# Row means folded into weights, variances by ScalarE, split fp32r products and a new engine order in a language-model tower

## The chip, the cores and the metric

The kernel runs on one core of one Trainium2 chip. The metric is device time in microseconds (us) of the whole program; lower is better.

## The reference

8 x 1024 token ids become rows of 256 numbers, go through one attention-like layer with phases, then through a layer of eight experts. Cut to what matters:

```python
h = token_embedding(x) @ proj * 16                  # 8192 rows of 256
n = layernorm(h)
key, value, query = n @ Wk.T + bk, n @ Wv.T + bv, n @ Wq.T + bq
kp = tanh(key @ Wkp.T + bkp) * phase_scale;  qp = tanh(query @ Wqp.T + bqp) * phase_scale
re, im = cumsum64(value * cos(kp)), cumsum64(value * sin(kp))    # within chunks of 64 rows
r = (re * cos(qp) + im * sin(qp)) / 16
h = h + n + (layernorm(r) * g + b) @ Wo.T + bo
f = layernorm(h)
# experts: each of 8 takes the 1024 best-scoring free rows, in turn
h = h + f + gelu(layernorm(f)[rows_e] @ w1[e] + b1[e]) @ w2[e] + b2[e]
```

A layernorm needs the mean and the variance of each row of 256.

## The kernel before

The 8192 rows are cut into 16 tiles of 512 (`MT`), each of four subs of 128 rows. The front makes h for all tiles, row by row, and stores it in a DRAM scratch; then a search picks each expert's 1024 rows, and the experts gather, multiply and scatter them. Each engine has its own hand-written queue: a loop over iterations u in which the stages of up to five successive tiles stand in a fixed order; semaphores connect the queues.

One tile goes through the front as follows. POOL gathers embedding rows (`gather_rows`, L360). TensorE (PE) transposes them (`embed_T`), ScalarE (ACT) evacuates them (`ev_eT`), PE multiplies by the projection (`embed_project`, L1326) into two PSUM banks that the four subs share in turn. VectorE (DVE) makes mean and variance by bn_stats and bn_aggr (`embed_stats`, L897 and L901), two subs (a pair) at a time; POOL makes scale, shift and scale plus one (`embed_scales`, `embed_plus`, L371 to L388); ACT writes the normalised xhat (`make_xhat`, L552) and DVE the residual r1 (`residual`, L912), after which the bank is free. PE transposes xhat (`memory_T`, L1341), ACT evacuates it to xT (`round_xT`, L560), and PE makes the key, query and value products (`project_kqv`, L1356): six outputs of 128x512, each of two f32 matmuls of 512 columns. ACT takes the tanh, the whole turns, sine, absolute value and cosine; DVE the fraction of a turn (`fraction`, L922), the four `bind` products (L930), two running sums (`sum_chunks`, L935) and the two products and the addition of `retrieve` (L942 to L955). PE transposes the result for the statistics (`retrieved_T`, L1364) and multiplies it by Wo (`mix_out`, L1379). DVE adds the residual (`mix_residual`, L970) and takes statistics of the new row (`mixed_stats`, L973). POOL turns these into the row's four scalars (`row_scalars`, L397 to L421) and the scores (`save_scores`, L423); SP stores the tile's rows with their scalars (`store`, L310). Two buffers of hrow alternate between tiles, and `mix_residual` of tile m waits for the store of tile m-2.

In POOL's loop `row_scalars` and `save_scores` of tile u-3 stand ahead of `embed_scales(u + 1, 0)`, which the next `residual` waits for:

```python
                run(retrieved_scale, u - 2)
                run(gather_rows, u + 2, 0)
                ...
                    run(row_scalars, u - 3)
                    run(save_scores, u - 3)
                run(embed_scales, u + 1, 0)
                run(embed_plus, u + 1, 0)
```

The prologue folds weights: centroids into the projection and Wo (`fold_centre`, `fold_table`, `fold_out`), the attention norm's gain into Wo (`fold_mix`), and the phase matrices into the key and query weights (`fold_keys`, L863 and L1298). In the experts, the up products already split weights and rows into a part rounded to fp32r and the rest, and add three fp32r matmuls for each f32 one (`up`, L1465).

Of the kernel before, what the change touches and what calls it, by code (L numbers as in the profile page):

```python
# [30 lines left out]
ALU = mybir.AluOpType  # L31
# [17 lines left out]
def tower(nc, t):  # L49
# [15 lines left out]
    with ctx:  # L65
# [22 lines left out]
        minus1 = sb("minus1", [P, SUBS])  # L88
# [79 lines left out]
        def sba(name, shape, dt=F32):  # L168
# [3 lines left out]
        proj = sba("proj", [P, 3, CE])  # L172
# [5 lines left out]
        woT, gwo = (raw[:, at + n * KC * CE:at + (n + 1) * KC * CE].rearrange("p (k n) -> p k n", k=KC)  # L178
                    for n in range(2))
        at += 2 * KC * CE  # L180
# [4 lines left out]
        wkqv = sba("wkqv", [P, 3, KC, D])  # L185
        wout = sba("wout", [P, KC, CE])
        bo_bc = sba("bo_bc", [P, D])
        crow = sba("crow", [P, CE])
        erow = sba("erow", [P, 2, SUBS, 344])
        eT = sba("eT", [P, 2, 3 * P])  # L190
        xT = sba("xT", [P, KC, MT])
# [24 lines left out]
        names = """tok_loaded proj_loaded table_loaded wo_loaded woT_loaded keys_loaded wv_loaded consts vec_loaded prep_act prep_dve gained centred table_ready cent_ready out_ready mixed folded mean_psum bias_psum table_psum out_psum mix_psum kbias_psum query_psum key_psum row_ready  # L216
            eT_psum eT_ready h0_psum h0_stats h0_meanvar h0_steps h0_scales h0_plus xhat_ready r1_ready
            xT_psum xT_ready kqv_psum tanh_done turn_whole turn_frac turn_abs sin_ready cos_ready
            bound_ready mem_ready mr_cos mi_sin retrieved
            rT_psum r_stats r_meanvar r_steps r_scale wo_psum h1_ready h1_stats h1_meanvar row_steps row_scales  # L220
# [18 lines left out]
        def run(stage, m, *which):  # L239

            if 0 <= m < NM:
                stage(m, *which)

# [40 lines left out]
        def _(sp):  # L284
# [4 lines left out]
            sp.dma_start(bo_bc[:, :], t["bo"].partition_broadcast(P)).then_inc(S.woT_loaded, 16)  # L289
            for dst, name in ((wq, "wq"), (wqpT, "wqpT"), (wk, "wk"), (wkpT, "wkpT")):  # L290
                sp.dma_start(dst[:, :, :], t[name].rearrange("(k p) n -> p k n", p=P)).then_inc(S.keys_loaded, 16)
            sp.dma_start(wkqv[:, 2], t["wvT"].rearrange("(k p) n -> p k n", p=P)).then_inc(S.wv_loaded, 16)
# [32 lines left out]
        def _(pl):  # L325
# [15 lines left out]
            const(pl.memset(minus1[:, :], -1.0))  # L341
# [29 lines left out]
            def embed_scales(m, pair):  # L371
                a = slice(2 * pair, 2 * pair + 2)
                g = slice(m * SUBS + 2 * pair, m * SUBS + 2 * pair + 2)
                pl.wait_ge(S.h0_meanvar, SUBS * m + 2 * pair + 2)
                base = [0]

                def link(ins):
                    _link(pl, S.h0_steps, 6 * m + 3 * pair, base, ins)
                link(pl.tensor_tensor(sc_e[:, 0, a], mv_e[:, a, 1], eps[:, 0:2], ALU.add))
                pl.tensor_tensor(sc_e[:, 2, a], mv_e[:, a, 0], minus1[:, 0:2], ALU.mult).then_inc(S.h0_steps, 1)  # L380
                base[0] += 1
                link(pw(sc_e[:, 1, a], sc_e[:, 0, a]))
                pl.tensor_tensor(shift[:, g], sc_e[:, 2, a], sc_e[:, 1, a], ALU.mult).then_inc(S.h0_scales, 1)  # L383

            def embed_plus(m, pair):

                a = slice(2 * pair, 2 * pair + 2)
                pl.tensor_tensor(sc_e[:, 3, a], sc_e[:, 1, a], plus1[:, 0:2], ALU.add).then_inc(S.h0_plus, 1)  # L388
# [8 lines left out]
            def row_scalars(m):  # L397

                pl.wait_ge(S.h1_meanvar, SUBS * (m + 1))
                base = [0]  # L400
                b = m % 2
                mean, var = mv_h[:, b, :, 0], mv_h[:, b, :, 1]
                both = hrow[:, b, :, CE:CE + 4:2]
                s_, nms, rs, last = (hrow[:, b, :, CE + n] for n in range(4))
                nm, nmrs = (nm_h[:, n, :] for n in range(2))

                def link(ins):
                    _link(pl, S.row_steps, 5 * m, base, ins)

                def count(ins):  # L410
                    ins.then_inc(S.row_steps, 1)
                    base[0] += 1
                count(pl.tensor_scalar(sc_h[:, :, 0], var, 1.0 + EPS, EPS * EPS, ALU.mult, ALU.add))
                count(pl.tensor_scalar(sc_h[:, :, 1], var, 1.0, EPS, ALU.mult, ALU.add))
                link(pl.tensor_tensor(nm, mean, minus1[:, :], ALU.mult))
                link(pl.tensor_tensor(both, sc_h[:, :, :], neg_half[:, :].unsqueeze(2).broadcast_to([P, SUBS, 2]),
                                      ALU.pow))
                link(pl.tensor_tensor(nmrs, nm, rs, ALU.mult))
                pl.tensor_tensor(nms, nm, s_, ALU.mult)
                pl.tensor_tensor(rs, rs, plus1[:, :], ALU.add)  # L420
                pl.tensor_tensor(last, nmrs, shift[:, m * SUBS:(m + 1) * SUBS], ALU.add).then_inc(S.row_scales, 1)  # L421

            def save_scores(m):  # L423
# [4 lines left out]
                                 hrow[:, b, :, CE:CE + 1].broadcast_to([P, SUBS, E]), ALU.mult  # L428
# [6 lines left out]
            def last_scores(m):  # L435

                pl.wait_ge(S.h1_meanvar, SUBS * (m + 1))
                base = [0]
                b = m % 2
                mean, var = mv_h[:, b, :, 0], mv_h[:, b, :, 1]  # L440
                s_, nms, rs, last = (hrow[:, b, :, CE + n] for n in range(4))
                nm, nmrs = (nm_h[:, n, :] for n in range(2))

                def link(ins):
                    _link(pl, S.row_steps, 5 * m, base, ins)
# [3 lines left out]
                                 hrow[:, b, :, CE:CE + 1].broadcast_to([P, SUBS, E]), ALU.mult  # L449
# [6 lines left out]
                link(pl.tensor_tensor(nm, mean, minus1[:, :], ALU.mult))  # L456
                link(pw(rs, sc_h[:, :, 1]))
                pl.tensor_tensor(nms, nm, s_, ALU.mult)
                pl.tensor_tensor(nmrs, nm, rs, ALU.mult).then_inc(S.row_steps, 1)
                pl.wait_ge(S.row_steps, 5 * m + 6)  # L460
                pl.tensor_tensor(rs, rs, plus1[:, :], ALU.add)
                pl.tensor_tensor(last, nmrs, shift[:, m * SUBS:(m + 1) * SUBS], ALU.add).then_inc(S.row_scales, 1)
# [8 lines left out]
            for u in range(NM + 4):  # L471
                run(gather_rows, u + 1 if u > 0 else -1, 3)
                run(embed_scales, later(u), 1)
                run(embed_plus, later(u), 1)
                run(retrieved_scale, u - 2)
                run(gather_rows, u + 2, 0)
                if u - 3 == NM - 1:
                    last_scores(u - 3)
                else:
                    run(row_scalars, u - 3)  # L480
                    run(save_scores, u - 3)
                run(embed_scales, u + 1, 0)
                run(embed_plus, u + 1, 0)
                run(gather_rows, u + 2, 1)
                run(gather_rows, u + 2, 2)
# [40 lines left out]
        def _(ac):  # L526
# [20 lines left out]

            def make_xhat(m, s):
                ac.wait_ge(S.h0_scales, 2 * m + s // 2 + 1)
                if s == 0:  # L550
                    wait_after(ac, S.xT_psum, 2 * (m - 1))
                ac.activation(xhat[:, m % 2, s, :], embed_bank(m, s)[:, NE:CE], ACT.Identity,  # L552
                              scale=sc_e[:, 1, s:s + 1], bias=shift[:, m * SUBS + s:m * SUBS + s + 1]
                              ).then_inc(S.xhat_ready, 1)

            def round_xT(m, k):
# [3 lines left out]
                ac.activation(xT[:, k, :], banks[3 + k][:, :], ACT.Copy).then_inc(S.xT_ready, 1)  # L560
# [38 lines left out]
            for s in range(SUBS):  # L599
                ev_eT(0, s)  # L600
            for s in range(SUBS):
                make_xhat(0, s)
            for u in range(NM + 3):
                run(ev_eT, later(u), 0)
                run(tanhs, u - 2, 3)
                run(whole_turns, u - 2, 3)
                run(make_xhat, later(u - 1), 2)
                run(make_xhat, later(u - 1), 3)
                run(ev_eT, later(u), 1)
                run(sine, u - 2, 1)  # L610
                run(round_xT, u - 1, 0)
                run(round_xT, u - 1, 1)
                run(ev_eT, later(u), 2)
                run(absolute, u - 2, 1)
                run(cosine, u - 2, 1)
                run(tanhs, u - 1, 0)
                run(ev_eT, later(u), 3)
                run(whole_turns, u - 1, 0)
                run(make_xhat, later(u), 0)
                run(tanhs, u - 1, 1)  # L620
                run(make_xhat, later(u), 1)
                run(whole_turns, u - 1, 1)
                run(tanhs, u - 1, 2)
                run(whole_turns, u - 1, 2)
# [975 lines left out]
```

## Time and profile before

| | us |
|---|---|
| median of 3 runs | 953.61 (951.81 to 953.61) |
| the profiled execution | 958.93 |
| its span, first to last instruction | 957.2 |
| PE / DVE / ACT / POOL busy | 848.2 / 768.0 / 578.3 / 379.3 |
| mean granted TensorE clock, share of full speed | 0.936 |

A row of a timeline gives the start, the length, the engine, the line in the kernel, the operation, output <- inputs, shapes and the count of merged instructions; in brackets, how long the engine sat idle ahead of it and what released it. PE rows overlap at their ends, since matmuls are pipelined, so the cost of one is read from start to start. "bank" is PSUM, "work" a scratch tile of the front, "r" the tile r1.

### The profile page before, as it was taken

What the parts mean: (1) busy time and instruction counts of PE and PEld (TensorE: products, weight loads), DVE (VectorE), ACT (ScalarE), POOL (GpSimd) and SP (SyncE); (2) the same over time, 40 slices, a digit from 0 to 9 for tenths busy, and PEclk for the clock granted to TensorE, in tenths of its full rate; (3) what the DMA queues carried; (4) which work ended last, traced back from release to release, by engine and by line L of the source; (5) the groups of instructions that cost most, each with busy time, mean ns of one, the idle gap of its engine ahead of it and who ended that gap; (6) DMA issues with size and microseconds to landing.
All of it is one profiled execution on the core that took longest, in us unless ns stands there. A gap on an engine that the chain in (4) does not pass through costs nothing.

```text
span 957.2 us, 14768 instructions
## 1 busy us (share of the span) xinstructions
PE 848.2 (89%) x4656; PEld 661.3 (69%) x4656; DVE 768.0 (80%) x1846; ACT 578.3 (60%) x985; POOL 379.3 (40%) x572
## 2 busy tenths in 40 slices
PE   6989999999999999863039999999999999999996
PEld 6656565555555555432038889888889988889996
DVE  2478888888888888898878889898988989888432
ACT  2566666666666666643028485675857667585772
POOL 5344655665555555354030330423324033331431
PEclk9999999999999999996559899999989989998999
DMA  7211121111111111001040130414104041230110
GB/s 210 85 30 29 53 52 52 50 44 47 46 47 35 53 52 44 23 23 67 0 138 1 53 125 2 149 34 131 53 23 150 12 144 40 79 105 12 57 40 34
DMA packets 33807, 58.10 MB, mean 61 GB/s; under 512 B 5614, under 2 KB 25538, under 8 KB 33730
## 3 DMA queue, kind: packets, MB, share of 16 engines
q0 software_dynamic: 9216, 28.06, 10.3%
q1 hardware_dynamic: 23554, 28.47, 9.1%
q8 instruction: 38, 0.62, 0.3%
q10 hardware_dynamic: 960, 0.63, 0.2%
q14 instruction: 39, 0.32, 0.1%
HBM read 40.23 MB, written 16.91 MB: 60 GB/s over the span
## 4 chain that ended last, share of the span: by engine, by line
PE 48%; DVE 4%; issue 1%; DMA 1%; ACT 1%; POOL 0%; POOLq 0%; DVEq 0%; ACTq 0%
PE bank L1465 20%; PE bank L1482 19%; PE bank L1442 5%; PE bank L1332 2%; PE bank L1480 1%; DVE above L1038 1%; DVE cnt L1042 1%; DMA hrow<-h_rows,lists 1%; PE bank L1427 0%; DVE cand L1034 0%; POOL out_rows L502 0%; DVE st_h L897 0%; DVE hrow L970 0%; DVE steps L887 0%; DVE flag L1059 0%
## 5 line engine op out<-in xcount | busy, mean ns | idle before, releaser
L1356 PE MATMUL bank<-xT,wkqv 128*128 128x512 f32 x384 | 179.0, 598 | 2.1 <-ACT xT L560 2.1
L495 POOL DMA_INDIRECT hrow<-h_rows,lists x64 | 67.7, 1058 | 253.9 <-DVE lists L1135 234.3
L1482 PE MATMUL bank<-w2hi,hhi 128*128 128x256 f32 x512 | 148.5, 290 | 0.0
L1482 PE MATMUL bank<-w2lo,hhi 128*128 128x256 f32 x512 | 144.5, 282 | 0.0
L1482 PE MATMUL bank<-w2hi,hlo 128*128 128x256 f32 x512 | 144.5, 282 | 0.0
L710 ACT ACTIVATE hf<-bank,b1s 128x512 f32<-128x512 f32 x128 | 87.6, 684 | 86.1 <-PE bank L1465 49.7
L1326 PE MATMUL bank<-proj,eT 128*128 128x264 f32 (+1 forms) x384 | 100.6, 399 | 24.5 <-DVE r L912 24.3
L502 POOL DMA_INDIRECT out_rows<-xhat,lists x64 | 64.7, 1010 | 121.2 <-DVE xhat L1174 104.5
L1166 DVE TENSOR_TENSOR hlo<-hf,hhi 128x512 fp32r<-128x512 f32 x128 | 87.3, 686 | 29.2 <-ACT hhi L717 28.5
L1356 PEld LDWEIGHTS bank<-xT,wkqv 128*128 128x128 f32 x384 | 68.8, 192 | 60.3 <-issue 56.6
L1326 PEld LDWEIGHTS bank<-proj,eT 128*128 128x128 f32 (+1 forms) x384 | 69.9, 195 | 42.4 <-issue 33.3
L1482 PEld LDWEIGHTS bank<-w2hi,hhi 128*128 128x128 f32 x512 | 97.7, 191 | 1.9
L1482 PEld LDWEIGHTS bank<-w2lo,hhi 128*128 128x128 f32 x512 | 97.8, 191 | 1.3
L1482 PEld LDWEIGHTS bank<-w2hi,hlo 128*128 128x128 f32 x512 | 97.5, 191 | 0.0
L1465 PE MATMUL bank<-nhi,w1hi 128*128 128x512 f32 x256 | 90.9, 438 | 1.3 <-ACT nhi L702 1.2
L1465 PE MATMUL bank<-nhi,w1lo 128*128 128x512 f32 x256 | 85.1, 415 | 0.0
L1465 PE MATMUL bank<-nlo,w1hi 128*128 128x512 f32 x256 | 83.8, 410 | 0.0
L717 ACT ACTIVATE hhi<-hf 128x512 fp32r<-128x512 f32 x128 | 80.0, 625 | 1.9
L363 POOL DMA_INDIRECT erow<-in_table,row_of x64 | 70.3, 1099 | 15.7 <-issue 15.3
L935 DVE TENSOR_TENSOR_SCAN bm<-resets,bm 128x1024 f32<-128x1024 f32 x32 | 72.7, 2273 | 0.0
L1379 PE MATMUL bank<-wout,pr 128*128 128x264 f32 x256 | 67.6, 390 | 0.5 <-DVE hrow L970 0.5
L552 ACT ACTIVATE xhat<-bank,shift,sc_e 128x256 f32<-128x256 f32 x64 | 34.1, 558 | 56.1 <-POOL shift L383 56.1
(195 smaller groups left out, 1820.4 us busy)
## 6 DMA issues: line engine op xcount, KB each, us to landing
h_rows<-hrow SPq DMA_DIRECT2D x16, 520.0 KB, 3.1
w1s<-in_w SPq DMA_DIRECT2D x8, 1024.0 KB, 5.6
w2s<-in_w SPq DMA_DIRECT2D x8, 1024.0 KB, 9.6
erow<-in_table,row_of POOLq DMA_INDIRECT x64, 3.7
b2s<-in_b SPq DMA_DIRECT2D x8, 128.0 KB, 3.5
hrow<-h_rows,lists POOLq DMA_INDIRECT x64, 2.8
out_rows<-xhat,lists POOLq DMA_INDIRECT x64, 2.4
work<-in_proj ACTq DMA_DIRECT2D x1, 340.0 KB, 4.7
```

Of the source, the lines that this page charges most:

```text
L363: pl.indirect_dma_start(erow[:, m % 2, s, 0:W], None, t["table"], bass.IndirectOffsetOnAxis(ap=row_of[:, m * SUBS + s:m * SUBS + s + 1], a ...
L495: pl.indirect_dma_start(grow[:, kb, s, :], None, h1_rows, which).then_inc(g_rows[kb][s], 16)
L502: pl.indirect_dma_start(t["out"], to, orow[:, kb, s, :], None).then_inc(o_stored[kb][s], 16)
L710: ac.activation(hf[:, f % 2, :], banks[f % 2][:, :], ACT.Gelu_apprx_tanh, bias=b1s[:, e % 2, f:f + 1]).then_inc(S.gelu_done, 1)
L717: ac.activation(hhi[:, f, :], hf[:, f % 2, :], ACT.Copy).then_inc(S.hhi_ready, 1)
L935: ve.tensor_tensor_scan(mem[:, n, :], resets[:, :], bound[:, n, :], 0.0, ALU.mult, ALU.add).then_inc(S.mem_ready, 1)
L1166: ve.tensor_tensor(hlo[:, f, :], hf[:, f % 2, :], hhi[:, f, :], ALU.subtract).then_inc(S.hlo_ready, 1)
L1326: x = mm(embed_bank(m, s)[:, 0:CE], eT[0:n, s % 2, k * P:(k + 1) * P], proj[0:n, k, :], start=(k == 0), stop=(k == len(WCH) - 1))
L1356: x = mm(bank[:, :], wkqv[:, w, k, c * P:(c + 1) * P], xT[:, k, :], start=(k == 0), stop=(k == KC - 1))
L1379: x = mm(mix_bank(m, s)[:, 0:CE], ret[:, m % 2, k, s * P:(s + 1) * P], wout[:, k, :], start=(k == 0), stop=(k == KC - 1))
L1465: x = mm(banks[f % 2][:, :], w[:, b, c, f * P:(f + 1) * P], rows[:, c, :], start=(w is w1hi and rows is nhi and c == 0), stop=(rows is nlo ...
L1482: x = mm(banks[2 + s][:, 0:D], h[:, f, a], w[:, f, :], start=False, stop=(f == FC - 1 and n == 2))
```

## The change

Four things, all in the front.

Means. The projection, Wo and bo are centred along their 256 output columns in the prologue (`scale_projection`, `centre_rows`, `centre_outputs`), so the products come out with a row mean of zero, and the row mean itself is a 265th column of both products. It is added back at the end as one scalar per row, `shift`, now copied from PSUM by a one-column copy in `residual`.

Variances. ACT squares each centred row with a sum over the columns as a second output (`embed_square`, `mixed_square`); `embed_stats` and `mixed_stats` on DVE are gone, and POOL's scalar work is shorter. `make_xhat` and the experts' `normalise` are Copy with a scale and no bias.

Products. The key, query and value weights are split into whi (rounded to fp32r) and wlo (the rest) in the prologue, and xT into xhi (ACT) and xlo (`low_xT` on DVE). Each output is six fp32r matmuls of 512 columns instead of two f32 ones.

Order. The loops of all four engines are rewritten; ACT and POOL now run one iteration later in their numbering.

```diff
+            def embed_square(m, s):
+                ac.wait_ge(S.h0_psum, SUBS * m + s + 1)
+                if s == 0:
+                    wait_after(ac, S.xT_psum, 2 * (m - 1))
+                ac.activation(xhat[:, m % 2, s, :], embed_bank(m, s)[:, NE:CE], ACT.Square, scale=1.0 / math.sqrt(D),
+                              accum_out=var_e[:, s:s + 1]).then_inc(S.h0_var, 1)
+            def mixed_square(m, s):
+                ac.wait_ge(S.h1_ready, SUBS * m + s + 1)
+                ac.activation(r1[:, m % 3, s, 0:D], hrow[:, m % 2, s, NE:CE], ACT.Square, scale=1.0 / math.sqrt(D),
+                              accum_out=var_h[:, m % 2, s:s + 1]).then_inc(S.h1_var, 1)
...
+            def split_weights(n, done, source):
+                for k in range(KC):
+                    ve.tensor_copy(whi[:, n, k, :], source(k)).then_inc(S.folded, 1)
+                    ve.wait_ge(S.folded, done + 2 * k + 1)
+                    ve.tensor_tensor(wlo[:, n, k, :], source(k), whi[:, n, k, :], ALU.subtract).then_inc(S.folded, 1)
...
+                ve.tensor_copy(shift[:, m * SUBS + s:m * SUBS + s + 1], embed_bank(m, s)[:, CE:CE + 1])
...
+            def low_xT(m, k):
+                ve.wait_ge(S.xhi_ready, 2 * m + k + 1)
+                if k == 0:
+                    wait_after(ve, S.kqv_psum, 6 * m)
+                ve.tensor_tensor(xlo[:, k, :], banks[3 + k][:, :], xhi[:, k, :], ALU.subtract).then_inc(S.xlo_ready, 1)
...
-                for k in range(KC):
-                    x = mm(bank[:, :], wkqv[:, w, k, c * P:(c + 1) * P], xT[:, k, :], start=(k == 0), stop=(k == KC - 1))
+                for wts in (whi, wlo):                                   # project_high
+                    for k in range(KC):
+                        mm(bank[:, :], wts[:, w, k, c * P:(c + 1) * P], xhi[:, k, :], start=(wts is whi and k == 0),
+                           stop=False)
+                for k in range(KC):                                      # project_low
+                    x = mm(bank[:, :], whi[:, w, k, c * P:(c + 1) * P], xlo[:, k, :], start=False, stop=(k == KC - 1))
```

The new loops, one iteration each, with a=u, b=u-1, c=u-2, d=u-3, e=u-4 for the tiles (ACT's and POOL's renumbered to match the others; X is `make_xhat`, SQe and SQm the two squares, P high and low product together):

```
PE    P(c,3) high(c,4) mix_out(e,2) low(c,4) embed_project(b,2) retrieved_T(d,0) embed_project(b,3) mix_out(e,3)
      embed_T(a,0) retrieved_T(d,1) P(c,5) embed_T(a,1) mix_out(d,0) memory_T(b,0) memory_T(b,1) embed_project(a,0)
      embed_T(a,2) P(b,0) mix_out(d,1) P(b,1) embed_project(a,1) embed_T(a,3) P(b,2)
DVE   residual(b,1) mix_residual(e,2) fraction(c,2) retrieved_stats(d,0) bind(c,0,0) bind(c,0,1) mix_residual(e,3)
      retrieved_stats(d,1) bind(c,1,0) bind(c,1,1) residual(b,2) fraction(c,3) mix_residual(d,0) low_xT(b,0) low_xT(b,1)
      residual(b,3) sum_chunks(c,0) sum_chunks(c,1) fraction(b,0) real_part(c) mix_residual(d,1) fraction(b,1)
      imag_part(c) residual(a,0) retrieve(c)
ACT   X(b,2) X(b,3) SQm(e,3) whole_turns(c,3) ev_eT(a,1) round_xT(b,0) round_xT(b,1) sine(c,1) absolute(c,1) ev_eT(a,2)
      tanhs(b,0) cosine(c,1) SQm(d,0) whole_turns(b,0) tanhs(b,1) SQe(a,0) whole_turns(b,1) SQe(a,1) ev_eT(a,3) tanhs(b,2)
      X(a,0) whole_turns(b,2) SQm(d,1) X(a,1) sine(b,0) absolute(b,0) SQe(a,2) cosine(b,0) SQm(d,2) SQe(a,3) tanhs(b,3)
      ev_eT(a+1,0)
POOL  retrieved_scale(d) gather_rows(a+1,0) gather_rows(a+1,1) embed_scales(a,0) embed_plus(a,0) gather_rows(a+1,2)
      row_scalars(e) save_scores(e) embed_scales(a,1) embed_plus(a,1) gather_rows(a+1,3)
```

## Rows read from the trace of the kernel before

**Rows 1.** the page's busy tenths in 40 slices of 23.9 us each
```profile
PE   6989999999999999863039999999999999999996
...
PEclk9999999999999999996559899999989989998999
```
**Rows 2.** busy us of each engine in four stretches, bounded by starts of L955
```profile
64.32:388.85 324.53, 299.15 (x1192) 189.59 (x1192) 283.23 (x576) 209.74 (x366) 190.26 (x327) 1.00 0.18 48
388.85:411.64 22.79, 19.66 (x64) 11.16 (x65) 20.59 (x41) 15.44 (x22) 9.45 (x14) 0.93 0.00 1
411.64:430.42 18.78, 9.79 (x38) 5.89 (x36) 17.85 (x34) 8.32 (x9) 8.21 (x10) 0.93 0.08 29
430.42:446.13 15.71, 6.92 (x28) 5.47 (x28) 13.20 (x52) 2.04 (x1) 10.53 (x28) 0.72 0.20 69
```
**Rows 3.** timeline of DVE in one steady tile: start us, us, engine, line
```profile
211.67 0.49 DVE L912 SCALAR_TENSOR_TENSOR r<-bank,sc_e,crow 128x264 f32<-128x264 f32 x1 [1.68 <-POOL sc_e L388]
...
217.46 0.72 DVE L897 BATCH_NORM_STATS2 st_h<-hrow 128x6 f32<-128x256 f32 x2
...
218.49 0.73 DVE L897 BATCH_NORM_STATS2 st_r<-bank 128x6 f32<-128x256 f32 x2
...
220.04 2.72 DVE L930 SCALAR_TENSOR_TENSOR bm<-bank,vecs,work 128x512 f32<-128x512 f32 x4
...
227.21 0.25 DVE L901 BATCH_NORM_AGGREGATE mv_h<-st_h 128x2 f32<-128x6 f32 x2
...
237.01 0.49 DVE L912 SCALAR_TENSOR_TENSOR r<-bank,sc_e,crow 128x264 f32<-128x264 f32 x1 [1.68 <-POOL sc_e L388]
```
**Rows 4.** timeline of POOL in the same tile
```profile
227.56 0.19 POOL L413 TENSOR_SCALAR sc_h<-mv_h 128x4 f32<-128x4 f32 x1 [5.36 <-DVE mv_h L901]
...
236.13 0.20 POOL L383 TENSOR_TENSOR shift<-sc_e 128x2 f32<-128x2 f32 x1
```
**Rows 5.** timeline of ACT in the same tile
```profile
220.51 0.72 ACT L574 ACTIVATE turns<-work,turns_of 128x512 int32<-128x512 f32 x1
221.14 1.01 ACT L552 ACTIVATE xhat<-bank,shift,sc_e 128x256 f32<-128x256 f32 x2
222.04 0.38 ACT L544 ACTIVATE eT<-bank 128x256 f32<-128x256 f32 x1
222.30 0.27 ACT L545 ACTIVATE eT<-bank 84x128 f32<-84x128 f32 x1
...
236.36 0.56 ACT L552 ACTIVATE xhat<-bank,shift,sc_e 128x256 f32<-128x256 f32 x1 [4.33 <-POOL shift L383]
```
**Rows 6.** timeline of PE in the same tile
```profile
212.31 1.58 PE L1326 MATMUL bank<-proj,eT 128*128 128x264 f32 x6 [1.02 <-DVE r L912]
...
217.11 1.88 PE L1356 MATMUL bank<-xT,wkqv 128*128 128x512 f32 x4
218.83 0.49 PE L1315 MATMUL bank<-ident,erow 128*128 128x128 f32 x3
...
223.97 1.57 PE L1326 MATMUL bank<-proj,eT 128*128 128x264 f32 x6 [1.11 <-DVE r L912]
```
**Rows 7.** timeline of PE in the experts, fp32r products
```profile
640.94 0.63 PE L1465 MATMUL bank<-nhi,w1hi 128*128 128x512 f32 x2
...
643.68 0.28 PE L1482 MATMUL bank<-w2hi,hhi 128*128 128x256 f32 x1
```
**Rows 8.** L416, the power of row_scalars: durations ns min/median/max
```profile
L416 POOL TENSOR_TENSOR hrow<-sc_h,neg_half x15: 1637/3739/3775, 104.0 to 438.8; 128x8 f32<-128x8 f32 x15
```
**Rows 9.** timeline of DVE in the prologue
```profile
26.36 0.36 DVE L869 TENSOR_TENSOR fbias<-bank,vecs 128x1 f32<-128x1 f32 x4 [0.47 <-PE bank L1305]
28.19 0.75 DVE L873 COPY wkqv<-bank 128x256 f32<-128x256 f32 x2 [1.48 <-PE bank L1294]
```
**Rows 10.** the table load before the front
```profile
L531 ACT ACT_TABLE_LOAD  x1: 1283/1283/1283, 2.8 to 2.8; - x1
```
**Rows 11.** the page's DMA issues, the store of rows
```profile
h_rows<-hrow SPq DMA_DIRECT2D x16, 520.0 KB, 3.1
```

More of the change, by code:

```diff
@@ L470, in _ @@
                 embed_plus(0, pair)
[L471 to L478, printed above, removed]
-                else:
[L480 to L485, printed above, removed]
+            for u in range(NM + 5):
+                run(retrieved_scale, u - 4)
+                run(gather_rows, third(u), 0)
+                run(gather_rows, third(u), 1)
+                run(embed_scales, later(u - 1), 0)
+                run(embed_plus, later(u - 1), 0)
+                run(gather_rows, third(u), 2)
+                if u - 5 == NM - 1:
+                    last_scores(u - 5)
+                else:
+                    run(row_scalars, u - 5)
+                run(save_scores, u - 5 if u - 5 < NM - 1 else -1)
+                run(embed_scales, later(u - 1), 1)
+                run(embed_plus, later(u - 1), 1)
+                run(gather_rows, third(u), 3)
             def gather(e, kb, s):
@@ L551, in make_xhat @@
                     wait_after(ac, S.xT_psum, 2 * (m - 1))
-                ac.activation(xhat[:, m % 2, s, :], embed_bank(m, s)[:, NE:CE], ACT.Identity,
-                              scale=sc_e[:, 1, s:s + 1], bias=shift[:, m * SUBS + s:m * SUBS + s + 1]
-                              ).then_inc(S.xhat_ready, 1)
+                ac.activation(xhat[:, m % 2, s, :], embed_bank(m, s)[:, NE:CE], ACT.Copy,
+                              scale=sc_e[:, 1, s:s + 1]).then_inc(S.xhat_ready, 1)
             def round_xT(m, k):
@@ L559, in round_xT @@
                     wait_after(ac, S.kqv_psum, 6 * m)
-                ac.activation(xT[:, k, :], banks[3 + k][:, :], ACT.Copy).then_inc(S.xT_ready, 1)
+                ac.activation(xhi[:, k, :], banks[3 + k][:, :], ACT.Copy).then_inc(S.xhi_ready, 1)
             def tanhs(m, n):
@@ L600, in _ @@
                 ev_eT(0, s)
+                if s:
+                    embed_square(0, s - 1)
+            embed_square(0, SUBS - 1)
             for s in range(SUBS):
                 make_xhat(0, s)
-            for u in range(NM + 3):
-                run(ev_eT, later(u), 0)
[L605 to L624, printed above, removed]
-                run(sine, u - 1, 0)
-                run(absolute, u - 1, 0)
-                run(cosine, u - 1, 0)
@@ new lines, in _ @@
+            for u in range(NM + 5):
+                run(make_xhat, later(u - 2), 2)
+                run(make_xhat, later(u - 2), 3)
+                run(mixed_square, u - 5, 3)
+                run(whole_turns, u - 3, 3)
+                run(ev_eT, later(u - 1), 1)
+                run(round_xT, u - 2, 0)
+                run(round_xT, u - 2, 1)
+                run(sine, u - 3, 1)
+                run(absolute, u - 3, 1)
+                run(ev_eT, later(u - 1), 2)
+                run(tanhs, u - 2, 0)
+                run(cosine, u - 3, 1)
+                run(mixed_square, u - 4, 0)
+                run(whole_turns, u - 2, 0)
+                run(tanhs, u - 2, 1)
+                run(embed_square, later(u - 1), 0)
+                run(whole_turns, u - 2, 1)
+                run(embed_square, later(u - 1), 1)
+                run(ev_eT, later(u - 1), 3)
+                run(tanhs, u - 2, 2)
+                run(make_xhat, later(u - 1), 0)
+                run(whole_turns, u - 2, 2)
+                run(mixed_square, u - 4, 1)
+                run(make_xhat, later(u - 1), 1)
+                run(sine, u - 2, 0)
+                run(absolute, u - 2, 0)
+                run(embed_square, later(u - 1), 2)
+                run(cosine, u - 2, 0)
+                run(mixed_square, u - 4, 2)
+                run(embed_square, later(u - 1), 3)
+                run(tanhs, u - 2, 3)
+                run(ev_eT, later(u), 0)
@@ L686, in normalise @@
                     wait_after(ac, S.nbT_psum, KC * k)
-                ac.activation(nb[:, s, :], grow[:, kb, s, 0:D], ACT.Identity, scale=grow[:, kb, s, D:D + 1],
-                              bias=grow[:, kb, s, D + 1:D + 2]).then_inc(S.nb_ready, 1)
+                ac.activation(nb[:, s, :], grow[:, kb, s, 0:D], ACT.Copy, scale=grow[:, kb, s, D + 1:D + 2]).then_inc(S.nb_ready, 1)
             def evac_nbT(e, kb, c):
@@ L815, in gain_centroids, with mean_of @@
                                      ).then_inc(S.gained, 1)
+            def mean_of(out, rows):
+                ve.tensor_reduce(out, rows, AX.X, ALU.add).then_inc(S.rows_summed, 1)
+                summed[0] += 1
+                ve.wait_ge(S.rows_summed, summed[0])
             def scale_projection():
@@ L1397, in _ @@
             for u in range(NM + 4):
+                run(project_high, u - 2, 3)
+                run(project_low, u - 2, 3)
+                run(project_high, u - 2, 4)
+                run(mix_out, u - 4, 2)
+                run(project_low, u - 2, 4)
+                run(embed_project, later(u - 1), 2)
                 run(retrieved_T, u - 3, 0)
```

238 lines of the change are left out of this document (120 added, 118 removed).

## The prediction

> **What bounds the kernel now.** I read the page's busy tenths first [rows 1]: PE stands at 8 and 9 tenths from the start to about 410 us at the full clock, has a hole, and is full from 520 us on. The second half, the experts, is one unbroken row of matmuls that the change leaves alone: of its code only one ScalarE scaling loses a bias operand. So only what moves the end of the first half ("front") counts. I cut the front into stretches at the starts of the `retrieve` addition, one per tile [rows 2]. Thirteen of the sixteen tiles lie between 64.32 and 388.85: 324.53/13 = 24.96 us a tile, in which PE is busy 23.0, DVE 21.8, ACT 16.1, POOL 14.6.
>
> No engine is full, so a loop of waits sets the tile. It can be read from three timelines. DVE starts the residual of sub 0 at 211.67, having waited 1.68 us for POOL, works without a gap to the second group of mixed statistics, and ends that at 227.46 [rows 3]. POOL starts `row_scalars` with it at 227.56, and its queue holds the next tile's `embed_scales` behind it, so `shift` comes at 236.13 [rows 4]. ACT makes xhat at 236.36 [rows 5], and DVE starts the same residual at 237.01 [rows 3]. So 15.79 + 0.10 + 8.77 + 0.68 = 25.34 us, the steady period. PE loses its share as two waits for that residual, 1.02 and 1.11 us [rows 6].
>
> **What the change does to each engine, per tile.** I name tiles by iteration u: a=u, b=u-1, c=u-2, d=u-3, e=u-4.
>
> PE. Six products of two f32 matmuls become six of six fp32r matmuls. Four records of one product take from 217.11 to 218.83, 1.72 us [rows 6]. The trace has the new form in the experts: twelve fp32r matmuls of 512 columns from 640.94 to 643.68, 2.74 us, so 1.37 for six [rows 7]. Gain 6 x 0.35 = 2.1 us. The 265th column is 0.4% of some 9 us, nothing. PE: 23.0 - 2.1 = 20.9 us.
>
> DVE. Two pairs of embed and two of mixed statistics go. One pair takes 217.46 to 218.49, 1.03 us: -4.1. Two `low_xT` subtractions of 128x512 come; the nearest row is `bind`, same width, one PSUM and one SBUF source, four from 220.04 in 2.72: 0.66 each, +1.3 [rows 3]. Four one-column copies out of PSUM: the four one-column additions took 0.36 together [rows 9], and 0.15 is the length of one alone, so 0.3 to 0.6. DVE: 21.8 - 4.1 + 1.3 + 0.4 = 19.4 us.
>
> ACT. Eight Squares with an accumulated sum come, which no row shows. Lower bound: the 256-wide Copy out of PSUM, next start after 0.26. Upper: the 512-wide conversion, 0.72. I take xhat, 256 wide out of PSUM with a per-row operand: two in 0.90, 0.45 each, as it is nearest in width and source [rows 5]. ACT: 16.1 + 8 x 0.45 = 19.7, bounds 18.2 to 21.9. The dropped bias operand of xhat is worth 0 to 0.8 us a tile; I take 0.
>
> POOL. It loses two operations in each `embed_scales`, three in `row_scalars`. It was not full; what counts is its order: `embed_scales` of pair 0 now stands ahead of `row_scalars`.
>
> So the old loop is cut twice: the mixed statistics leave DVE, and the residual no longer waits behind `row_scalars`. What is late next? I laid the four new orders side by side, PE's product (c,3) at 0, with the lengths above and 0.1 to 0.2 us from engine to engine, as the rows show. PE is then nearly gapless. Product (c,5) ends at 9.8; two binds end at 11.3; the transpose of sub-bank 1, which overwrites what they read, could start at 11.5 and starts 0.1 later. `embed_project` (a,1) ends at 18.7, its Square at 20.3, `embed_scales` at 21.5, xhat at 21.9; DVE comes to that residual at 23.0, and `embed_project` (a,2) is due at 24.1, so 0.4 is left. The cosine that `bind` needs ends as DVE arrives, about 27.2. Behind a wait of ACT for Square (a,2) stand that cosine and tanh (b,3); behind POOL's wait for the same Squares stand a gather, which has a whole tile of room, and `row_scalars`. So PE's own work is what is left: I take 21.0 us a tile, 20.9 and 0.1 of waits. From below, the starts of PE's rows added up without waits give 20.3.
>
> **The sum,** against the profiled execution of 958.93 us (span 957.2):
> - Prologue and ramp to the first `retrieve` at 64.32. DVE now halves three weight matrices into rounded and rest. The value part hides in DVE's wait before 28.19; the query and key parts make two 0.38 us copies [rows 9] into two copies and two subtractions each, some +1.3 before the first products. The row sums of proj, woT and bo_bc (nine steps each of three short operations) lie where DVE waits for TensorE's folds; uncovered they would cost 6 us. Nine products before 64.32 give -3.1, statistics off the path about -1.2. Together -3.0, bounds +3 and -5.
> - Steady part: 13 x (24.96 - 21.0) = -51.5.
> - The next-to-last interval, 22.79 [rows 2]: three statistics pairs of 1.03 out, two low parts of 0.66 in, a shorter PE wait: -2.6. The last, 18.78: two pairs out, -2.1.
> - Tail, 15.71 from the last `retrieve` to the search: four pairs go, one of which lay beside POOL: -3.1.
> - Experts: 0.
>
> Sum -62.3: 896.6 for that execution. It lies 5.3 over the median of the runs shown, 953.61, so 891.3, said as 891.
>
> **Rivals.**
> (A) ScalarE becomes the bound. In my layout ACT waits 1.2 us a tile at 0.45 a Square. At the upper bound of 0.72 it has 21.9 + 1.2 = 23.1 of chain: 13 x 1.6 more, up to 919. For: an accumulated sum has to be written out, and every slack of ACT is under 0.4. Against: plain 256-wide rows are 0.26 to 0.45.
> (B) A wait loop stays. If the slack of 0.4 at the residual, or at the cosine, is used up on every tile by 2 to 3 us, a tile takes 23 to 24: 917 to 930. For: the old kernel lost 2 us in just that way [rows 6]. Against: in the layout no wait comes back enlarged.
> (C) The products don't get cheaper between f32 work, and keep 1.72: 23.0 + 0.1 a tile, 891 + 13 x 2.1 = 918. Against: fp32r rows stand at 0.23 beside f32 transposes in the experts.
> (D) Slower than before. hrow has two buffers, and `mix_residual` of tile m waits until tile m-2 is stored. The store starts after `row_scalars`, which now stands behind `embed_scales` and a gather. The loop: `embed_project` (a,1) ends 18.7, `row_scalars` starts 23.1, takes up to 4.8 with its power at 3.74 [rows 8], store 0.4 + 3.1 [rows 11], so 31.4; then `mix_residual`, two low parts, and back to `embed_project` (a,1) 6.1 later: 37.5, a loop of 18.8. It decides from 21.0 on, and is slower than before from 25.0, if POOL's power and the store took 6.2 us more than in these rows. At 26.5 a tile: 891 + 13 x 5.5 = 963. Against: the power took 1.64 alone, and the longest when DVE ran scans beside it.
> (E) Square needs another function table. The trace shows one table load, 1.28 us, before the whole front, for copy, tanh, sine and absolute value alike [rows 10]. Squares stand at seven separate places of a tile: 14 loads x 1.28 = 18 us, 19.7 + 18 = 38 a tile, near 1110. The Trainium skill, "ScalarE: Activation LUTs", section "What ACT_TABLE_LOAD costs", puts each switch at 1283 ns and a drain, 2.66 us together, which would make it worse; the row agrees with its 1283 ns.
>
> **How the numbers follow.** Forecast (20.3 to 21.8 a tile, 878 to 902) 0.58, A 0.16, B 0.14, C 0.05, D 0.06, E 0.01. The time is the forecast's, 891. Lower end 878: 20.3 a tile (-9) and the ramp at its better bound (-2), rounded outward by 2. Upper end 922: takes in A and C whole and the nearer part of B; outside stay D, E, half of B and a little below, together about 0.18. Faster by over 0.2% (about what a measurement here tells from no change): all but D and E, 0.93; D reaches past no change, same 0.01; slower 0.06.
>
> **What would show it.** Starts of `retrieve` 20.5 to 21.5 us apart; PE busy about 20.9 of a tile and its waits under 0.5; six fp32r matmuls in 1.37; DVE near 19.4, ACT near 19.7; no wait of DVE on POOL's sc_e. Wrong if PE waits over 1 us a tile, if a Square with its sum takes over 0.6, if the granted clock of the front leaves 1.00, or if the experts get longer.

## The result, and the profile after

The changed kernel takes 892.64 us, median of 4 runs (891.58 to 892.94), against 953.61 of the kernel before; the ratio is 0.936, 95% interval 0.9345 to 0.9377. The profiled execution took 892.58 us, its span 890.8.

The page's busy tenths, as in [rows 1], 22.3 us a slice:

```profile
PE   6999999999999998403599999999999999999996
...
PEclk9999999999999999755698989999899899998999
```

PE is at 9 tenths from the second slice to the 15th, and the hole comes after 16 slices (some 356 us) in place of 17 longer ones (some 407). The next view is the windows bounded by starts of `retrieve` (now L1005), as in [rows 2]; columns: stretch, its length, busy us (instructions) of PE, weight loads, DVE, ACT and POOL, granted clock, DMA share, GB/s.

```profile
62.60:330.69 268.09, 267.64 (x1345) 221.54 (x1346) 258.04 (x455) 241.17 (x571) 152.33 (x233) 1.00 0.20 55
330.69:350.59 19.90, 18.28 (x84) 13.88 (x82) 19.35 (x34) 16.59 (x32) 13.14 (x18) 1.00 0.16 55
350.59:366.18 15.59, 6.35 (x30) 4.82 (x30) 15.21 (x23) 8.17 (x15) 8.84 (x9) 0.84 0.04 14
366.18:379.86 13.68, 7.54 (x28) 5.99 (x28) 9.47 (x35) 3.48 (x13) 6.36 (x16) 0.75 0.18 62
```

Thirteen tiles take 268.09/13 = 20.62 us each: the first 19.60, the other twelve 20.71. PE is busy for all but 0.45 us of the stretch, DVE for 19.85 a tile, ACT for 18.55. The longest waits in that stretch (total us, times, longest):

```profile
POOL sc_e L380 <- ACT xhat L539: 94.9, 26, 8.8
...
DVE bm L980 <- PE bank L1408: 3.8, 12, 0.3
...
PE bank L1369 <- DVE r L955: 1.4, 1, 1.4
```

PE waits for 1.4 us at the very start, 1.2 of it ahead of the stretch, and for 0.2 once later; DVE never waits for POOL. Then timelines of one steady tile (columns as in [rows 3]): a product on PE, a Square on ACT, and, some 20 us later, the scalars on POOL and the residual on DVE.

```profile
203.47 0.63 PE L1399 MATMUL bank<-xhi,whi 128*128 128x512 f32 x2
203.94 0.63 PE L1399 MATMUL bank<-xhi,wlo 128*128 128x512 f32 x2
204.41 0.63 PE L1408 MATMUL bank<-xlo,whi 128*128 128x512 f32 x2
204.87 0.63 PE L1399 MATMUL bank<-xhi,whi 128*128 128x512 f32 x2
```
```profile
201.50 0.38 ACT L539 ACTIVATE xhat<-bank 128x256 f32<-128x256 f32 x1
201.77 0.20 ACT L539 ACTIVATION_READ_ACCUMULATOR xhat<-bank 128x1 f32 x1
201.86 0.72 ACT L573 ACTIVATE turns<-work,turns_of 128x512 int32<-128x512 f32 x1
```
```profile
223.75 0.70 POOL L380 TENSOR_TENSOR sc_e<-var_e,eps 128x2 f32<-128x2 f32 x1 [6.38 <-ACT xhat L539]
224.52 0.72 POOL L373 TENSOR_TENSOR sc_e<-sc_e,neg_half 128x2 f32<-128x2 f32 x1
225.32 1.32 POOL L387 TENSOR_TENSOR sc_e<-sc_e,plus 128x2 f32<-128x2 f32 x1
...
228.77 1.67 POOL L409 TENSOR_TENSOR hrow<-sc_h,neg_half 128x8 f32<-128x8 f32 x1
```
```profile
225.37 1.21 DVE L997 TENSOR_TENSOR pr<-bm,work 128x1024 f32<-128x1024 f32 x1
226.67 0.16 DVE L954 COPY shift<-bank 128x1 f32<-128x1 f32 x1
```

A product takes 204.87 - 203.47 = 1.40 us ([rows 6]: 1.72). A Square holds ACT 0.36 us from start to start. POOL makes the scales as soon as the Square is there, DVE comes to the residual with no wait ([rows 3]: 1.68), and the power of `row_scalars`, now behind them, takes 1.67 ([rows 8]: a median of 3.74 before).

### The profile page after: what moved, and what is told of

Read it like the earlier page. It is cut to its first block, busy times and chain, and to the rows that moved or that the text cites. A ratio compares the mean times of both kernels' runs of the same rounds, so it can differ in the third digit from the quotient of the medians.

```text
span 890.8 us, 15124 instructions
## 1 busy us (share of the span) xinstructions
PE 809.8 (91%) x4848; PEld 699.5 (79%) x4848; DVE 742.3 (83%) x1710; ACT 612.2 (69%) x1241; POOL 340.6 (38%) x460
## 4 chain that ended last, share of the span: by engine, by line
PE 52%; DVE 4%; issue 1%; DMA 1%; ACT 1%; POOL 0%; POOLq 0%; DVEq 0%; ACTq 0%
PE bank L1523 22%; PE bank L1540 21%; PE bank L1500 5%; PE bank L1375 2%; PE bank L1538 1%; DVE above L1081 1%; DVE cnt L1085 1%; DMA hrow<-h_rows,lists 1%; PE bank L1431 1%; PE bank L1485 0%; DVE cand L1077 0%; POOL out_rows L488 0%; PE bank L1416 0%; DVE steps L933 0%; DVE flag L1102 0%
## 5 line engine op out<-in xcount | busy, mean ns | idle before, releaser
L1369 PE MATMUL bank<-proj,eT 128*128 128x265 f32 (+1 forms) x384 | 99.2, 395 | 1.4 <-DVE r L955 1.4
L367 POOL DMA_INDIRECT erow<-in_table,row_of x64 | 64.8, 1013 | 14.0 <-issue 14.0
L1431 PE MATMUL bank<-wout,pr 128*128 128x265 f32 x256 | 68.3, 392 | 0.4 <-DVE hrow L1020 0.4
L1399 PE MATMUL bank<-xhi,whi 128*128 128x512 f32 x192 | 67.1, 430 | 0.7 <-ACT xhi L559 0.7
L1408 PE MATMUL bank<-xlo,whi 128*128 128x512 f32 x192 | 63.2, 410 | 0.1
L380 POOL TENSOR_TENSOR sc_e<-var_e,eps 128x2 f32<-128x2 f32 x32 | 13.5, 421 | 127.0 <-ACT xhat L539 127.0
```

Of the source, the lines that this page charges most:

```text
L367: pl.indirect_dma_start(erow[:, m % 2, s, 0:W], None, t["table"], bass.IndirectOffsetOnAxis(ap=row_of[:, m * SUBS + s:m * SUBS + s + 1], a ...
L1369: x = mm(embed_bank(m, s)[:, 0:CE + 1], eT[0:n, s % 2, k * P:(k + 1) * P], proj[0:n, k, :], start=(k == 0), stop=(k == len(WCH) - 1))
L1399: mm(bank[:, :], wts[:, w, k, c * P:(c + 1) * P], xhi[:, k, :], start=(wts is whi and k == 0), stop=False)
L1431: x = mm(mix_bank(m, s)[:, 0:CE + 1], ret[:, m % 2, k, s * P:(s + 1) * P], wout[:, k, :], start=(k == 0), stop=(k == KC - 1))
```

## The experiments

Each run has its own runs of the kernel before beside it (medians 952.3 to 959.3), and its ratio is against those. Differences between medians of two runs can hold a few us of that scatter. "A tile" is the usual distance between starts of `retrieve` in the steady stretch.

**Products in f32 again**, without the low parts of the rows and of the weights.

```diff
-                for wts in (whi, wlo):
-                    for k in range(KC):
-                        mm(bank[:, :], wts[:, w, k, c * P:(c + 1) * P], xhi[:, k, :], start=(wts is whi and k == 0),
-                           stop=False)
+                for k in range(KC):
+                    x = mm(bank[:, :], whi[:, w, k, c * P:(c + 1) * P], xhi[:, k, :], start=(k == 0), stop=(k == KC - 1))
...
-                run(low_xT, u - 1, 0)
-                run(low_xT, u - 1, 1)
```

> The changed kernel with its key, query and value products put back to two f32 matmuls each and without the two low parts on DVE; all the rest stays new. Theory (after the change PE's own work sets the tile): six products of 1.72 us in place of 1.40 make 1.9 us more on PE, so a tile goes from 20.6 to some 22.5 us, 13 of them give 25 us, and with the ramp the time is 916 to 922 us, although DVE has 1.3 us less to do. Rival (DVE or a loop of waits through it sets the new tile too): the time stays at 893 us or falls to some 876 as DVE loses the low parts.

920.33 us, ratio 0.967 (0.9647 to 0.9689); a tile 22.60, as expected. The windows over eleven tiles:

```profile
106.14:354.79 248.65, 248.64 (x1014) 164.47 (x1013) 208.70 (x364) 204.09 (x486) 133.32 (x209) 1.00 0.20 54
```

PE is full here too, at the same clock, so the products' 1.9 us a tile are gained in full in the changed kernel: 22.60 - 20.71 = 1.89 = 6 x (1.72 - 1.40). It also shows what PE's old work costs without waits: 22.6, not the 23.0 of [rows 2].

**Variances on DVE again**, the pairs put into the new order, `embed_stats(a,0)` just ahead of `imag_part`; then the same with that pair ahead of `real_part`. One of ScalarE's eight Squares stands here for all.

```diff
-                run(embed_square, later(u - 1), 0)
...
+                run(embed_stats, later(u - 1), 1)
+                run(mixed_stats, u - 4, 0)
...
+                run(mixed_stats, u - 4, 1)
...
                 run(fraction, u - 1, 1)
+                run(embed_stats, later(u), 0)
                 run(imag_part, u - 2)
```

> The changed kernel with all eight variances of a tile taken back from ScalarE to DVE (bn_stats and bn_aggr, four pairs); means stay folded, products stay in three passes, and the order is the new one with the pairs put in where their inputs are ready. Theory: DVE gets 4 x 1.03 us on top of its 19.9 and becomes the bound at 24.0 to 24.5 us a tile; 940 to 948 us, so most of the gain is gone. Rival (the gain came from the cheaper products and the new order; who sums the variances matters little): under 905 us.

966.14 us, ratio 1.014 (1.010 to 1.018); a tile 25.47, more than either theory gave. DVE waits for what it has just asked for:

```profile
239.40 0.75 DVE L920 BATCH_NORM_STATS2 st_e<-bank 128x6 f32<-128x256 f32 x2
240.29 0.25 DVE L924 BATCH_NORM_AGGREGATE mv_e<-st_e 128x2 f32<-128x6 f32 x2
240.46 1.19 DVE L982 TENSOR_TENSOR pr<-bm,work 128x1024 f32<-128x1024 f32 x1
243.10 0.16 DVE L939 COPY shift<-bank 128x1 f32<-128x1 f32 x1 [1.44 <-ACT xhat L540]
```

> As the run with all variances on DVE (25.47 us a tile), but the first pair of the next tile's embed statistics stands ahead of real_part in place of imag_part, 2.3 us earlier, so that POOL's and ScalarE's steps between it and the residual lie beside DVE's work. Theory (DVE's own work, 23.3 busy and gaps, sets the tile, and the 1.44 us that DVE waited for xhat came from where the pair stood): 23.8 to 24.3 us a tile, 942 to 952 us. Rival (the loop through POOL and ScalarE closes at another place): 25 us or more, over 960 us.

942.38 us, ratio 0.990 (0.988 to 0.992); a tile 23.97, as expected. DVE's wait for xhat is gone, and DVE is 96% busy:

```profile
108.36:348.74 240.38, 211.78 (x1040) 170.62 (x1040) 231.17 (x511) 159.47 (x281) 129.52 (x191) 1.00 0.19 52
```

So in this order the variances on ScalarE are worth 942.4 - 892.6 = 50 us against the better of the two placings tried, and the place of a pair can cost another 24. The order was laid out for Squares on ScalarE; in another one the price can be lower.

**Both back**: f32 products and variances on DVE, in the two placings. Only folded means and the new order are left.

> The changed kernel with both put back: f32 products and variances on DVE; only the folded means and the new order are left of the change. Theory: DVE has 19.9 + 4.1 - 1.3 = 22.6 us and PE 22.5 a tile, two engines nearly full, so 22.8 to 23.8 a tile and 925 to 938 us: faster than with the three-pass products and variances on DVE, because there the low parts lie on the engine that bounds. Rival (each part has a gain of its own, and they add): some 25 us slower than with the variances alone put back.

959.82 us, ratio 1.008 (1.006 to 1.010); a tile 25.02. The theory's 22.8 to 23.8 is missed; nor is it 25 us slower than with the variances alone put back (966.14), as the rival had it.

> As the run with f32 products and variances on DVE (25.02 us a tile), with the same move of the first pair of embed statistics. Theory: DVE 22.2 and PE 22.5 to 22.8 us of work, no wait for xhat, 22.8 to 23.6 us a tile, 926 to 940 us; so between the two kernels with variances on DVE the three-pass products cost some 10 us. Rival (the wait comes back elsewhere): 24.5 us or more, over 950 us.

956.91 us, ratio 1.006 (1.004 to 1.008); a tile 25.02 again. DVE's wait for xhat is gone, yet nothing is gained, so the theory's time falls. Its claim that the three passes cost time where DVE is full falls too: 966 against 960 in the first placing, but 942 against 957 in the better one. The rival is the nearer, and the loop can be read from the timelines of PE and DVE:

```profile
212.93 0.60 PE L1400 MATMUL bank<-ident,pr 128*128 128x128 f32 x4
...
222.34 0.63 PE L1362 MATMUL bank<-ident,xhat 128*128 128x128 f32 x4 [1.82 <-DVE bm L963]
...
237.95 0.60 PE L1400 MATMUL bank<-ident,pr 128*128 128x128 f32 x4
```
```profile
213.57 0.76 DVE L918 BATCH_NORM_STATS2 st_r<-bank 128x6 f32<-128x256 f32 x2 [0.53 <-PE bank L1400]
...
220.81 1.38 DVE L963 SCALAR_TENSOR_TENSOR bm<-bank,vecs,work 128x512 f32<-128x512 f32 x2
```

PE transposes the retrieved rows at 212.93; DVE, having waited for them, starts its statistics 0.64 later; its last bind lets PE's second `memory_T` go 8.77 later, at 222.34; from there PE has work without a gap until the next such transpose, 15.61. Together 25.02. Three statistics pairs, some 3.1 us, lie between the wait and the bind. Taken out, the loop is 21.9, under PE's 22.6: in the f32 run above it does not close. With three passes PE's half of the loop holds five products that are 0.32 shorter, which makes it some 23.4, an estimate from these rows, under the 23.97 that DVE took there. So the variances leave not only DVE's sum but this loop. Means and order together, without the other two parts, bring nothing in the two placings tried (0.6% slower); what the folded means bring by themselves no run shows.

**The products alone, in the kernel before.**

> The kernel before with the three-pass products alone (weights split in the prologue, xT rounded on ScalarE, two low parts on DVE behind the first sum over chunks). Theory (the old tile was a loop through DVE, POOL and ScalarE): PE has 2 us less to do and gains nothing, the low parts lie in the loop with 1.3 us a tile; 964 to 976 us against 954. Rival (PE's work, 23.0 of 24.96 us, was the bound): 2 us a tile less, some 926 us.

987.95 us, ratio 1.038 (1.036 to 1.040); a tile 27.65, against 25.34 in [rows 3 to 5]. The old loop is longer by more than the theory had:

```profile
193.93 0.49 DVE L922 SCALAR_TENSOR_TENSOR r<-bank,sc_e,crow 128x264 f32<-128x264 f32 x1 [2.76 <-POOL sc_e L391]
...
209.59 1.26 DVE L930 TENSOR_TENSOR xlo<-bank,xhi 128x512 fp32r<-128x512 f32 x2
210.76 0.74 DVE L907 BATCH_NORM_STATS2 st_h<-hrow 128x6 f32<-128x256 f32 x2
211.65 0.25 DVE L911 BATCH_NORM_AGGREGATE mv_h<-st_h 128x2 f32<-128x6 f32 x2
```

From the residual to the end of the mixed statistics: 211.90 - 193.93 = 17.97, against 15.79. The low parts are 1.17 of the 2.18, two waits of DVE for PE 0.78. The rows show why DVE waits: the granted clock (the third number from the end in the last two lines) falls.

```profile
194.57 2.97 PE L1345 MATMUL bank<-proj,eT 128*128 128x264 f32 x6 [2.78 <-DVE r L922]
```
```profile
198.30 0.76 DVE L907 BATCH_NORM_STATS2 st_r<-bank 128x6 f32<-128x256 f32 x2 [0.60 <-PE bank L1388]
...
199.64 0.76 DVE L907 BATCH_NORM_STATS2 st_e<-bank 128x6 f32<-128x256 f32 x2 [0.18 <-PE bank L1345]
```
```profile
194.50:198.00 3.50, 3.43 (x10) 2.72 (x11) 3.20 (x5) 3.47 (x6) 2.52 (x3) 0.51 0.41 92
198.00:222.00 24.00, 19.79 (x96) 15.22 (x94) 19.87 (x43) 12.49 (x24) 12.76 (x24) 1.00 0.13 39
```

PE, with less to do, now waits 2.78 us for the residual in place of 1.02 ([rows 6]); behind that wait its granted clock is 0.51, the lower of its two levels (1.2 of 2.4 GHz), for some 3.5 us, and then 1.00 again; the later tiles do the same. The six `embed_project` records take 2.97 us in place of 1.58, and DVE waits for what follows. The second tile of this run, whose clock stayed at 1.00, took 26.54, which is 25.34 and 1.20: there the low parts are all that is added. Some 0.4 us of the 2.31 by which the usual tile is longer stays open, and so does why the clock falls: in the run with two gathers moved, further down, PE waits 3.07 us, and in most tiles the clock behind it stays at 1.00.

**POOL's order alone, in the kernel before**: `embed_scales(u + 1, 0)` and `embed_plus` moved ahead of `row_scalars` and `save_scores`.

> The kernel before with one move in POOL's loop: embed_scales and embed_plus of the next tile's pair 0 stand ahead of row_scalars and save_scores. Theory (the old tile was the loop DVE statistics, POOL row_scalars, POOL embed_scales, ScalarE xhat, DVE residual, 25.3 us): POOL's 5 us of row scalars leave the loop, DVE's wait of 1.68 us for POOL goes, and the tile falls to what PE's and DVE's own work allow, 23.2 to 23.9 us; 931 to 940 us. Rival (the loop was not what bound; the engines' shares did): within 3 us of 954.

940.93 us, ratio 0.983 (0.979 to 0.988); a tile 23.60, as expected, the time 1 us over the range. DVE's wait for POOL ahead of the residual is gone from the steady tiles: one move of two lines opens the old loop. This kernel, with f32 products and all statistics on DVE, is also the fairer start for the rest of the change: from it the changed kernel gains 48 us, and the f32 run above 21.

**POOL's old order, in the changed kernel**: `row_scalars` and `save_scores` ahead of `embed_scales(a,0)`; then the same with two gathers moved behind them.

> The changed kernel with POOL's old order: row_scalars and save_scores ahead of embed_scales and embed_plus of pair 0. Theory (after the change POOL waits 7 us a tile for ScalarE, and the row sums of squares are ready long before, so the row scalars find a hole either way): 889 to 896 us, no change. Rival (POOL's order carries a part of the gain in the changed kernel too): 2 to 5 us a tile more, 920 to 955 us.

915.61 us, ratio 0.957 (0.952 to 0.961); a tile 22.72. This expectation fell: DVE waits 2.40 us a tile for POOL. The rows of POOL and DVE in one tile:

```profile
206.43 2.03 POOL L403 TENSOR_SCALAR sc_h<-var_h 128x4 f32<-128x4 f32 x1
208.53 2.10 POOL L405 TENSOR_SCALAR sc_h<-var_h 128x4 f32<-128x4 f32 x1
210.72 3.23 POOL L409 TENSOR_TENSOR hrow<-sc_h,neg_half 128x8 f32<-128x8 f32 x1
```
```profile
206.19 4.46 DVE L985 TENSOR_TENSOR_SCAN bm<-resets,bm 128x1024 f32<-128x1024 f32 x2
```

> As the run with row_scalars ahead of embed_scales (22.72 us a tile), but with the two gathers that stood ahead of row_scalars moved behind save_scores, so that row_scalars starts 2.7 us earlier and its two scalings and its power end before DVE's two scans (4.5 us a tile) begin. Theory (in that run POOL's row scalars took 9.0 us in place of 3.6 because they ran beside the scans: 2.03 and 2.10 us for scalings of 0.19, 3.23 for a power of 1.68): they take 3 to 5 us again, embed_scales no longer waits behind them, 20.7 us a tile, 890 to 898 us. Rival (the order itself costs, whatever runs beside it): 22 us a tile or more, over 908 us.

926.0 us, ratio 0.972 (0.970 to 0.974); a tile 24.13. The operations that are now clear of the scans are short, and those that now lie beside them are long, though they are others:

```profile
209.96 0.20 POOL L405 TENSOR_SCALAR sc_h<-var_h 128x4 f32<-128x4 f32 x1
210.24 1.64 POOL L409 TENSOR_TENSOR hrow<-sc_h,neg_half 128x8 f32<-128x8 f32 x1
211.95 2.13 POOL L411 TENSOR_TENSOR hrow<-hrow,plus 128x4 f32<-128x4 f32 x1
214.03 2.23 POOL L412 TENSOR_TENSOR hrow<-hrow,shift 128x4 f32<-128x4 f32 x1
216.34 1.81 POOL L418 TENSOR_TENSOR scaled<-hrow 128x32 f32<-128x32 f32 x1
```
```profile
211.80 4.47 DVE L985 TENSOR_TENSOR_SCAN bm<-resets,bm 128x1024 f32<-128x1024 f32 x2
216.18 0.73 DVE L972 SCALAR_TENSOR_TENSOR work<-work,turns_of,turns 128x512 f32<-128x512 f32 x1
216.82 1.22 DVE L992 TENSOR_TENSOR pr<-bm,work 128x1024 f32<-128x1024 f32 x1
```

Each long one ends as a scan of 2.23 us ends (214.08 and 216.26), the last as `real_part` ends (218.15 against 218.04). So the theory's time was missed, since the three last operations came too late, but its cause is borne out, and the rival (the order as such), whose time came in, does not explain why operations that take 0.20 in the changed kernel took 2.13 and 2.23. What POOL's order is worth is where it puts `row_scalars`.

**Without the second pass** (`for wts in (whi,)`; wlo x xhi is left out).

> The changed kernel without the pass that multiplies the rest of the weights (wlo by xhi): four matmuls a product in place of six, so the products are less exact. Theory: PE loses 6 x 0.47 = 2.8 us of its 20.6 a tile, but DVE is at 19.9 and ScalarE at 18.6 with its waits, so the tile only falls to 19.9 to 20.2; 880 to 887 us. Rival (PE alone counts, DVE has room): the whole 2.8 us a tile, some 856 us.

884.14 us, ratio 0.924 (0.920 to 0.928); a tile 19.97. Of 2.8 us on PE only 0.74 is gained. DVE has no wait left:

```profile
102.32:321.95 219.63, 202.77 (x1012) 161.16 (x1012) 215.51 (x386) 202.20 (x485) 142.41 (x209) 1.00 0.23 61
```

That is DVE's own limit, 98% busy, 0.7 us below the changed kernel's.

**Every Square twice**, the first into scratch.

> The changed kernel with each of ScalarE's eight Squares of a tile made twice, the first into scratch. Theory: at 0.38 us a Square, 3.0 us come on top of ScalarE's 18.6 and of the 1 to 2 us that it has to wait; 22.0 to 23.0 us a tile and 910 to 924 us, which is the price that the prediction's case A gave to a Square of twice the length. Rival (ScalarE's idle 2 us a tile take most of it): under 903 us.

923.4 us, ratio 0.965 (0.960 to 0.969); a tile 22.95, ACT 210.39/229.50 = 92% busy. The added Squares, some 3 us, cost 2.2 a tile, but not by ScalarE's work alone: the rest of its time is a wait for POOL (first line: total us over ten tiles, times, longest).

```profile
ACT xhat L558 <- POOL sc_e L375: 18.1, 10, 1.8
```
```profile
218.48 1.91 POOL L382 TENSOR_TENSOR sc_e<-var_e,eps 128x2 f32<-128x2 f32 x1 [6.40 <-ACT xhat L543]
```
```profile
219.12 1.21 DVE L1003 TENSOR_TENSOR pr<-bm,work 128x1024 f32<-128x1024 f32 x1
```

The sums come later, and POOL's addition, 0.20 us at its median in this run as in the changed kernel, now starts beside DVE's `fraction` and ends with its `imag_part` (220.39 against 220.33). So a loop of ScalarE's work, 21.04 us, and that wait of 1.8 sets the tile. How near ScalarE's own work is to the bound at 20.71 the run does not show.

**Without the row sums of Wo and bo.**

> The changed kernel without the row sums and the centring of Wo and bo in the prologue (nine short operations on DVE; the means of these two are then not removed, so the result differs). Theory, as the prediction has it: they lie in DVE's wait for TensorE's folds, which the trace shows as 2.35 us left over behind them; the first retrieve starts within 0.3 us of 62.6, the time stays at 889 to 896 us. Rival (they push fold_mix, which the changed kernel starts 1.3 us later than the kernel before): the first retrieve at 61.3 or earlier.

892.27 us, ratio 0.937 (0.935 to 0.939); the first `retrieve` at 61.26. The start fits the rival, but the cause doesn't: the run above with the two gathers moved has these row sums, and its first `retrieve` is at 61.52; the one with POOL's old order has 62.25. One ramp differs from the next by a microsecond in kernels with the same prologue, and the row sums leave DVE 1.70 to 2.35 us of waiting for PE behind them in the traces that have them. The row sums of the projection stay in this run, so it says nothing of those.

## Why the prediction came out as it did

The two-way table, us a tile (median us), the variances on DVE in the better placing:

| | f32 products | three passes |
|---|---|---|
| variances on DVE | 25.02 (956.9) | 23.97 (942.4) |
| variances on ScalarE | 22.60 (920.3) | 20.71 (892.6) |

- **The old bound.** Shown: the loop DVE, POOL, ScalarE, DVE. Opening it at POOL gives 23.60; the low parts in it lengthen it although PE has less to do (26.54 at the full clock, 27.65 where the clock fell).
- **The new bound.** "PE's own work is what is left" is shown: PE full at 20.71, and 22.60 with the old products. DVE is next, at 19.97. How far off ScalarE is, no run gives; with 2.5 us more busy time a loop through it and POOL takes 22.95.
- **The steady tile was mis-sized**: 21.0 taken, 20.62 measured, which is 4.9 us over thirteen tiles; the other terms miss by 0.8 the other way. The failed step is "23.0 - 2.1 = 20.9": 23.0 was the busy time of a stretch with waits, where the row ahead of each wait counts to its end, while without a wait the next row overlaps that end. Where PE runs without waits its old work is 22.6; the products gave 1.9, not 2.1, since six matmuls take 1.40 and not 1.37; 22.6 - 1.9 = 20.7, and a first tile of 19.60 brings the mean to 20.62. The lower bound of 20.3, from starts, lay about as far under as the value taken lay over.
- **ScalarE.** A Square takes 0.36 to 0.40, not 0.45, and xhat 0.47 in place of 0.56: 18.55 a tile against 19.7 forecast. DVE: 19.85 against 19.4.
- **Ends.** Ramp -1.7 (taken -3.0, but it scatters by 1); next-to-last interval -2.9 (-2.6); last -3.2 (-2.1); tail -2.0 (-3.1). In the tail DVE waits 1.41 us for POOL's scale of the last tile, which the sum left out:

```profile
373.80 1.84 DVE L1020 SCALAR_TENSOR_TENSOR hrow<-bank,sc_r,r 128x265 f32<-128x265 f32 x4 [1.41 <-POOL sc_r L373]
```

  With -56.4 in the steady part and experts of 510.94 us against 511.07 the sum is -66.4; taken was -62.3.
- **The number was in part luck.** 891 lies 1.6 us from 892.64, but the sum missed by 4.1 us between the two profiled executions. The other way went the 5.3 us by which the profiled execution of the kernel before lay over its median: the prediction took them off, and the changed kernel's profiled execution lies at its median. Where those 5.3 us were, one trace can't show.
- **Slips in the working.** Rival A's "13 x 1.6" should be 13 x 2.1, which is what gives its 919. The row sums are six steps of three operations, not nine. D turns slower than before at some 25.8 us a tile, not 25.0, as its own price of 963 at 26.5 implies. None of them moves the forecast.
- **Rivals.** A: with ScalarE 21.0 us busy a tile takes 22.95, near the 23.1 it was priced at, but 1.8 of that is a wait for POOL that A had not named; Squares are short, so A does not come up. B: wait loops lie near: one through statistics, bind and `memory_T` closes in the run with both parts back (25.02), and at the residual, the place B named, PE waits 1.1 us a tile once every Square is made twice. C: the products stay cheap between f32 work, 1.40. D: no DVE wait on the store is seen at 20.71. E: the trace has one table load before the front, 1.28 us, as in [rows 10]; the Squares needed none.

## What to carry over

Cut the loop first, then shorten the work: the cheaper products lose 3.8% in the old kernel (part of it by the clock), gain 1.5% with the variances on DVE, and 3.0% with them on ScalarE. Look at the granted clock behind PE's waits before a loss is put down to the change itself. Take an engine's own work from starts of a stretch without waits, not from its busy time. Before a part of a change is priced, undo the cheapest fault of the kernel before: the move of two lines at POOL alone brings 1.7% of the change's 6.4%. Where POOL's small operations stand decides what they cost: keep them off the stretches in which DVE runs scans.

## What was not expected of the hardware

POOL operations on 4 to 32 elements per partition that take 0.20 to 0.25 us took 1.8 to 2.2 when they started beside a DVE scan or product with two SBUF inputs, and ended when that ended. The Trainium skill, "SBUF — State Buffer", section "Who interferes with whom", says that a DVE instruction with two SBUF inputs contends with a GpSimd (POOL here) instruction that reads SBUF, and that the port pair they share is an exclusive lock. The rows agree: 2.13 and 2.23 us beside scans of 2.23. The changed kernel pays a little of it too: its additions of 0.20 us at L380 and L387 take 0.70 and 1.32 in the tile shown above, where `real_part` and `imag_part` run.

The sum of a Square is a row of its own, 0.20 us, but it overlaps what follows: two rows of 0.38 and 0.20 hold ScalarE 0.36 us from start to start.
